# Spreading the inverse norms with products of 32 rows in four row tiles of the array

## The diff under test

Each spreading product reads only the 32 rows of its pair, of the weights and of inv_pk, and is placed in the row tile of the array that belongs to these partitions. The rows left out hold zeros in spread. The results, their banks, the waits and the order of the products are the same.

```diff
                         for j in range(4 * part, 4 * part + 4):
                             bank = take_bank(pe, b, "inv", j)
-                            pe.matmul(bank, spread[:, j, :], inv_pk[:], start=True, stop=True).then_inc(s_bc, 1)
+                            rows = slice(LOG_ROWS * (j % 4), LOG_ROWS * (j % 4 + 1))
+                            pe.matmul(bank, spread[rows, j, :], inv_pk[rows, :], start=True, stop=True,
+                                      tile_position=(rows.start, 0)).then_inc(s_bc, 1)
```

## The computation

```python
phi_q, phi_k = relu(q @ RF), relu(k @ RF)              # per head, [512, 64]
kv = einsum('bhnr,bhnd->bhrd', phi_k, v)
out = einsum('bhnr,bhrd->bhnd', phi_q, kv)
k_sum = phi_k.sum(axis=2)
normalizer = einsum('bhnr,bhr->bhn', phi_q, k_sum)[..., None] + STAB
out = out / normalizer
x = x + out.transpose(0, 2, 1, 3).reshape(b, n, 1024) @ W_out + b_out
```

## The kernel as it stood

| | |
|---|---|
| median of 3 runs | 2074.74 us (2072.51 to 2076.98) |
| the profiled execution | 2071.28 us, span 2069.1 us |
| TensorE (PE) busy | 1924.0 us, 93% |
| its weight loads (PEld) | 1406.1 us, 68% |
| VectorE (DVE) busy | 1444.7 us, 70% |
| ScalarE (ACT) busy | 1086.5 us, 53% |
| the spreading products (L1474) | 128, median 428 ns each, from 1274.6 to 2023.1 us |

### One profiled run, no edit

One profiled execution on the slowest core, in us unless ns is written; L12 is line 12 of the kernel. 1 busy time (PEld: TensorE's weight loads), 2 busy tenths in 40 slices (PEclk: granted clock), 3 DMA queues, 4 the chain that ended last, 5 costly groups with the idle time before them and its releaser, 6 DMA issues. The chain is left out here.

```text
span 2069.1 us, 42023 instructions
## 1 busy us (share of the span) xinstructions
PE 1924.0 (93%) x12407; PEld 1406.1 (68%) x12409; DVE 1444.7 (70%) x3427; ACT 1086.5 (53%) x2016; POOL 546.8 (26%) x597
## 2 busy tenths in 40 slices
PE   5999999999999999963999968999999999999996
PEld 3566656666666666542888856888888888778885
DVE  6778888787777778748965544666666666666655
ACT  1655666555566556542333325555555556555562
POOL 1222222222222222212620004333333333333311
PEclk9999999999999999986999988999999999999998
DMA  2340000000000000201532220000000000000000
GB/s 69 98 113 22 20 20 16 19 20 20 20 17 18 20 20 20 87 1 63 184 126 79 73 89 11 11 11 10 10 10 10 10 10 10 10 10 10 10 6 10
DMA packets 86465, 72.22 MB, mean 35 GB/s; under 512 B 10128, under 2 KB 72720, under 8 KB 86160
## 3 DMA queue, kind: packets, MB, share of 16 engines
q1 hardware_dynamic: 82320, 63.20, 10.8%
q0 software_dynamic: 4096, 8.40, 1.3%
HBM read 33.81 MB, written 20.97 MB: 26 GB/s over the span
## 5 line engine op out<-in xcount | busy, mean ns | idle before, releaser
L467 ACT ACTIVATE probs<-ps_b 128x512 f32<-128x512 f32 (+1 forms) x704 | 382.4, 560 | 327.7 <-PE ps_b L283 321.3
L525 DVE TENSOR_REDUCE neg_max<-ps_a 128x1 f32<-128x512 f32 (+3 forms) x704 | 422.0, 635 | 73.4 <-PE ps_a L274 73.2
L283 PE MATMUL ps_b<-q_pk,k_z 128*128 128x512 f32 (+3 forms) x1024 | 339.6, 383 | 2.0 <-ACT probs L467 1.9
L659 POOL TENSOR_SCALAR_AFFINE_SELECT probs<-probs 128x512 f32<-128x512 f32 x256 | 162.4, 635 | 641.8 <-ACT probs L467 641.8
L271 PE MATMUL ps_a<-k_z,q_pk 128*128 128x512 f32 (+1 forms) x704 | 291.3, 415 | 9.5 <-DMA k_z<-k_pk 6.1
L271 PEld LDWEIGHTS ps_a<-k_z,q_pk 128*128 128x128 f32 x704 | 134.5, 191 | 86.4 <-DVE neg_max L525 62.2
L299 PE MATMUL ps_o<-probs,v_pk 128*32 128x512 f32 (+3 forms) x2048 | 191.0, 445 | 0.0
L283 PEld LDWEIGHTS ps_b<-q_pk,k_z 128*128 128x128 f32 x1024 | 179.9, 196 | 8.7 <-ACT probs L467 7.1
L274 PE MATMUL ps_a<-mask_b,ident_b 128*128 128x128 bf16 (+2 forms) x704 | 179.4, 255 | 0.0
L274 PEld LDWEIGHTS ps_a<-mask_b,ident_b 128*128 128x128 bf16 x704 | 67.7, 96 | 126.0 <-issue 107.9
L1427 PE MATMUL ps<-xn,phi_k 128*128 128x130 f32 x1024 | 118.5, 276 | 0.0
(11 more groups left out here) (284 smaller groups left out, 4178.5 us busy)
## 6 DMA issues: line engine op xcount, KB each, us to landing
k_z<-k_pk SPq DMA_DIRECT2D x256, 64.0 KB, 2.0
x_sorted<-zeros SPq DMA_DIRECT2D x12, 512.0 KB, 4.8
x_in<-x_sorted SPq DMA_DIRECT2D x24, 256.0 KB, 2.8
y_sorted<-y_go SPq DMA_DIRECT2D x24, 256.0 KB, 2.3
w_gu<-in_w_gate SPq DMA_DIRECT2D x16, 256.0 KB, 2.8
w_gu<-in_w_up SPq DMA_DIRECT2D x16, 256.0 KB, 3.1
w_dn<-in_w_down SPq DMA_DIRECT2D x16, 256.0 KB
out<-x_res SPq DMA_DIRECT2D x16, 256.0 KB, 2.3
```

Source lines behind the costliest of these rows:

```text
L283: last = pe.matmul(ps_b[score_bank(B_BANKS, g, u)][:, h * n:(h + 1) * n], k_z[:, g, h0 + h, kb * P:(kb + 1) * P], q_pk[:, g, 0:n], start=( ...
L467: act.activation(probs[:, s % 2, h0:h0 + heads, 0:n], ps_b[score_bank(B_BANKS, g, u)][:, 0:heads * n].rearrange("p (h c) -> p h c", h=head ...
L525: dve.tensor_reduce(neg_max[:, ga % 2, s, h0:h0 + heads], ps_a[score_bank(A_BANKS, ga, u)][:, 0:heads * n].rearrange("p (h c) -> p h c", h ...
L659: pool.affine_select(out=diag, in_=diag, compare_op=ALU.is_ge, fill=0.0, base=0, pattern=[[0, GH], [-1, P]], channel_multiplier=1).then_in ...
```

## Expected

TensorE was taken to set the pace in the second layer's batches. A gain of 0.4 us less 0.1 gave 0.3 a batch, 5 us in 16 batches: 2070 us, in 2062 to 2078.

## On the chip

Slower: a run takes 0.78% more time than it did.

The changed kernel takes 2091.48 us, the median of six runs (2085.9 to 2096.38); six runs of the kernel before give 2074.62 us (2072.51 to 2076.98). The ratio is 1.0078, 95% interval 1.0068 to 1.0088: 0.8% slower. The profiled execution has a span of 2083.7 us, so 14.6 us more than before, and is the fastest of the six.

The account below looks back on a forecast made before the run.

Parts of the forecast that it names:

- way to the other side: Row tiles follow one another as before; four tiling changes a batch cost 0.1 us each: 2081 us; chance of slower 0.17.
- the sum: Second layer's batches: 0.4 us gained less 0.1 added gives 0.3 us a batch, 5 us over 16 batches.
- That step: TensorE, second-layer batches, busy 49.23 of 49.70 us at full clock: what leaves its stream is time, unless a wait swallows it.
- Side by side: Second four spreading products of a batch: four row tiles at once take 0.46 us, against 1.01 back to back.
- The gaps: Entering and leaving row tiles: 0.1 to 0.2 us at the second four, about 0.1 leaving the first four.
- Waits: Behind the spreading products, VectorE and the waits follow TensorE and should move up with it; no size of its own.

## Review

### Why the prediction was wrong

The forecast was 2070 us, in 2062 to 2078, with 2081 us by the strongest way to the other side; the measured median is 2091.48, against 2074.62 before.

**The main cause is the granted clock, which the sum took for full.** With 32 rows in the first four of a batch's eight spreading products the granted clock falls from 1.00 to 0.50 some 0.3 us behind them, for 3.4 us, and a fall costs 1.63 us: the products of w_down that follow, the first half, take 4.06 us in place of 2.43. The profiled execution has seven falls, 11.4 us; it is 14.6 us longer than the one before, with 1.6 us given back by the row tiles and 3.9 us more ahead of the stage, which no run ties to the change. With 128 rows in the first four and row tiles in the second four alone the kernel took 2070.27 us and had none; the other way round it took 2085.4 us and had five. With row tiles of 64 rows, whose first four have the same waits and gaps, it took 2075.51 us and had none. With the first three narrow products issued twice, which fills the waits, it took 2074.79 us and had four. So it is narrow work in a stretch with waits for banks that brings the clock down, and not the gaps of the changes of tiling. The waits alone don't do it, and more of the narrow work in them makes the falls rarer. The counts of falls are those of one profiled execution each.

**That step failed.** The prediction read that the clock was full in a batch of the kernel before, took from it that what the change takes from TensorE's stream is time, and so made the full clock a condition of the sum without a reason that it would last. It asked what the change does to the time of the stream, not what it does to the work by which the clock is held. The first four can't gain from row tiles, since their banks come free one by one; that was said, and "may add about 0.1 us" was all the harm seen in them. Every fall of this kind that the profiled executions show came with them in row tiles, alone or with the others; with row tiles in the second four alone the kernel was 4.8 us faster than before.

**Side by side: right.** The second four take 0.44 us from their first start to w_down, not 1.01; the forecast had 0.46, from four column tiles. The Trainium skill, "TensorE: Matmul & The Clock Gate", section "Measured speedup vs the span model", gives a factor of 3.07 for four such tiles, by which an estimate was 0.33 us. The trace has 1.01 / 0.44 = 2.3, with the gap to w_down in it, and the measurement decides.

**The gaps: right in kind, too small in size.** "About 0.6" us for the second four with entering and leaving was 0.44 + 0.17 + 0.11 = 0.72 us where they alone are in row tiles. Leaving the tiles of the first four was put at 0.1 and measures 0.18 (0.08 ahead of w_down and 0.10 in it). In the changed kernel the balance is 0.10 us a batch, 1.6 us, not 0.3 and 5. The Trainium skill, "TensorEngine Tiling (Array Packing)", section "Key Properties", says that changing the tiling mode drains the engine; this trace is in line with it, with w_down starting 0.42 us after the fourth product in place of 0.34; it shows the gap, not what fills it.

**The way to the other side was the wrong one.** It had row tiles that follow one another, and 0.1 us for each of four changes, 0.4 a batch. The changes cost 0.08 + 0.28 + 0.11 = 0.47 us, but the tiles don't follow one another, and the 0.57 us saved by the second four pay for them. The time came out slower, as it said, for another reason, the clock.

**Waits: right.** No wait swallowed the gain. With the second four alone in row tiles the saving in the stream, 0.29 us a batch or 4.6 us, came out as 4.8 us of the time.

What stays open: why the falls in the profiled execution begin in the ninth batch, and how many an execution has. The six runs of the changed kernel span 10.5 us, and their mean clocks go from 0.965 down to 0.960. That can't be turned into a number of falls, since the mean clock of the kernel before also varies, from 0.970 to 0.975 over its runs, and part of the clock lost lies ahead of this stage. Another estimate goes by the medians: 2091.48 us for the changed kernel and 2070.27 with 128 rows in the first four differ by 21.2 us, of which 0.18 a batch, 2.9 us, are gaps; the other 18.3 would be some 11 falls of 1.63 us, give or take three, as the time ahead of the stage differs by up to 5.6 us between the profiled executions. The falls of the other executions weren't counted one by one.

### What to carry to other kernels

Packing small products into row tiles pays where several stand back to back with their banks free, by more than the entering and leaving, here 0.57 us against 0.28. Where each waits for a bank they gain nothing, and narrowing them takes work from the array, which can cost half the clock for microseconds of what follows, here 3.4 us in seven batches in a row. Rows of zeros that run in the shadow of a wait cost nothing, and here they held the clock: with them in the first four and row tiles in the second four the kernel was at its fastest, 2070.27 us. After such a change, look at the granted clock in short windows, since a mean of 0.965 against 0.975 doesn't say where it was lost: more of it was lost ahead of this stage too.

### What the runs showed of the hardware

- The clock fell though TensorE's busy share in the profile was as high as before (346.92 of 350 us in both kernels, granted clock 1.00 before and 0.97 after). With the first three products issued twice it fell with no idle time of TensorE shown in the stretch. The busy share of the profile doesn't tell a product of 32 rows (0.50 us for one) from one of 128 (0.50).
- Between 32 and 64 rows in the first four products, with their waits and gaps equal, lay the difference between seven falls and none in the profiled executions, and between mean clocks of 0.960 to 0.965 and of 0.970 to 0.974 over all runs.
- Four products in four row tiles: 0.44 us up to the next full product; four products in two row tiles of 64 rows: 0.66; without tiles 1.01.
- A product of 32 rows and 16 columns in a row tile between full products, with its two changes of tiling, cost 0.20 us behind a wait and 0.37 in a dense stream.
